# Convolution layer of a graph network: node data as three bf16 parts for the expansion matmuls

## The edit

The array of node rows is kept as three bf16 parts: the value rounded to bf16, the rest rounded to bf16, and what is then left. The three are made in `prepare`: ScalarE's copy out of PSUM writes the first part, VectorE subtracts it from PSUM into fp32, ScalarE copies that into the second, VectorE subtracts again into the third. The turned one-hot is written as bf16. Each expansion becomes three bf16 matmuls that add up in one PSUM bank. The masks of the maxima (`pen`, `pent`) are stored in bf16, and to make room some tiles of `prepare` are laid into the array of sums, which is not in use at that time.

```diff
+        self.h = scratch[:, 4500:4500 + G * P].rearrange("p (g n) -> p g n", g=G)
+        self.left = scratch[:, 0:2 * G * 322].rearrange("p (b g f) -> p b g f", b=2, g=G)
...
-    ohT = ph.sb("ohT", [P, OHB, 2, P], BF16 if gat else F32)
+    ohT = ph.sb("ohT", [P, OHB, 2, P], BF16 if gat or conv else F32)
...
                     for u in range(2):
                         behind(pe, s("logits"), 2 * n - 3 + u)
                         pe.nop(nofuse=True)
-                        pe.matmul(ex_ps[:, 2 * (n % 2) + u, 0:F], ohT[:, n % OHB, u, :], mine, start=True, stop=True
-                                  ).then_inc(s("ex"), 1)
+                        for k in range(3):
+                            last = pe.matmul(ex_ps[:, 2 * (n % 2) + u, 0:F], ohT[:, n % OHB, u, :], mine[:, k * F:(k + 1) * F],
+                                             start=(k == 0), stop=(k == 2))
+                        last.then_inc(s("ex"), 1)
...
         d.norm_vector(v, ch, i, d.group(self.T.xs, i), self.h, "ln").then_inc(s("h"), 1)
+        if i:
+            self.rest(v, i - 1)
         v.wait_ge(s("qT_ps"), i + 1)
...
         last.then_inc(s("qT"), 1)
+        if i:
+            self.low(v, i - 1)
...
+    def part(self, i, k):
+        return self.T.nd322[:, i * G:(i + 1) * G, k, :]
+
+    def rest(self, v, i):
+        v.wait_ge(self.s("high"), i + 1)
+        v.tensor_tensor(self.left[:, i % 2], self.pt[:, 0:G, 0:322], self.part(i, 0), ALU.subtract
+                        ).then_inc(self.s("rest"), 1)
+
+    def middle(self, a, i):
+        a.wait_ge(self.s("rest"), i + 1)
+        a.copy(self.part(i, 1), self.left[:, i % 2]).then_inc(self.s("middle"), 1)
+
+    def low(self, v, i):
+        v.wait_ge(self.s("middle"), i + 1)
+        v.tensor_tensor(self.part(i, 2), self.left[:, i % 2], self.part(i, 1), ALU.subtract).then_inc(self.s("low"), 1)
 
     def tensor(self, pe, i):
         pe.wait_ge(s("h"), i + 1)
+        if i:
+            pe.wait_ge(s("rest"), i)
...
         last.then_inc(s("td_ps"), 1)
-        pe.wait_ge(s("td"), i + 1)
...
         a.dma_start(rows_of(self.table, i), self.h).then_inc(s("h_out"), 16)
+        if i:
+            self.middle(a, i - 1)
...
-        a.copy(self.T.nd322[:, i * G:(i + 1) * G, :], pt[:, 0:G, 0:322]).then_inc(s("td"), 1)
+        a.copy(self.part(i, 0), pt[:, 0:G, 0:322]).then_inc(s("high"), 1)
...
-    T.pen = c.sb("pen", [4 * ROW, NCH + 1, P + 1])
-    T.pent = c.sb("pent", [1, NCH + 1, 2, ROW])
+    T.pen = c.sb("pen", [4 * ROW, NCH + 1, P + 1], BF16)
+    T.pent = c.sb("pent", [1, NCH + 1, 2, ROW], BF16)
...
-    T.nd322 = c.sb("nd322", [P, NB, 322], stack=nodes)
+    T.nd322 = c.sb("nd322", [P, NB, 3, 322], BF16, stack=nodes)
```

More of the change, by code:

```diff
@@ L141, in bcast, with prepare @@
     return ap.unsqueeze(axis).to_broadcast(shape)
-def prepare(c, T, x_in, heads_in, dst_rows, pairs, W, table):
+def prepare(c, T, x_in, heads_in, dst_rows, pairs, W, table, scratch):
     nc = c.nc
@@ L184, in prepare @@
     dstf = ph.sb("dstf", [P, QK, HALO])
-    relf = ph.sb("relf", [P, QK, GE])
-    srcf = ph.sb("srcf", [P, QK, GE])
+    relf, srcf = [scratch[:, 5140 + k * QK * GE:5140 + (k + 1) * QK * GE].rearrange("p (k e) -> p k e", k=QK)
+                  for k in range(2)]
     rel_b = ph.sb("rel_b", [P, QK, GE], BF16)
     newf = ph.sb("newf", [P, QK, GE + 1])
-    penf = ph.sb("penf", [P, QK, GE + 1])
+    penf = ph.sb("penf", [P, QK, GE + 1], BF16)
     later = dstf[:, :, 0:GE]
@@ L194, in prepare @@
     pt = ph.ps("pt", [P, 8, 512])
-    node_in = NodeIn(c, T, ph, pt, W, table)
-    d_pen = c.dram("d_pen", [2 * QN, P + 1])
+    node_in = NodeIn(c, T, ph, pt, W, table, scratch)
+    d_pen = c.dram("d_pen", [2 * QN, P + 1], BF16)
     d_meta = c.dram("d_meta", [QN, 6])
@@ L339, in _ @@
             ch.link(v.tensor_copy(dstf[:], gp[:, :, :, 1]))
-            v.tensor_tensor(relf[:], dstf[:, :, 1:GE + 1], bcast(blk128[:], [P, QK, GE], 2), ALU.subtract
+            v.tensor_tensor(relf, dstf[:, :, 1:GE + 1], bcast(blk128[:], [P, QK, GE], 2), ALU.subtract
                             ).then_inc(s("relf"), 1)
             v.wait_ge(s("relf"), 1)
-            v.tensor_scalar(rel_b[:], relf[:], 255.0, None, ALU.min).then_inc(s("rel_b"), 1)
-            v.tensor_copy(srcf[:], gp[:, :, 1:GE + 1, 0]).then_inc(s("srcf"), 1)
+            v.tensor_scalar(rel_b[:], relf, 255.0, None, ALU.min).then_inc(s("rel_b"), 1)
+            v.tensor_copy(srcf, gp[:, :, 1:GE + 1, 0]).then_inc(s("srcf"), 1)
             ch.link(v.tensor_tensor(newf[:], dstf[:, :, 1:GE + 2], dstf[:, :, 0:GE + 1], ALU.not_equal))
@@ L383, in _ @@
                 node_in.vector(v, in_ch, i)
+            node_in.rest(v, NG - 1)
+            node_in.low(v, NG - 1)
         @block.scalar
@@ L388, in _ @@
                 node_in.scalar(a, i)
+            node_in.middle(a, NG - 1)
             a.wait_ge(s("h_out"), 16 * NG)
@@ L1051, with __init__ @@
 class NodeIn:
-    def __init__(self, c, T, ph, pt, W, table):
+    def __init__(self, c, T, ph, pt, W, table, scratch):
         self.d = Dense(c, T, "in", ph=ph, pt=pt)
@@ L1060, in __init__ @@
         sb = ph.sb
-        self.h = sb("h", [P, G, P])
+        self.h = scratch[:, 4500:4500 + G * P].rearrange("p (g n) -> p g n", g=G)
         self.wq, self.bq, self.kx = sb("wq", [P, 2 * P]), sb("bq", [P, 2]), sb("kx", [P, 2, 161])
-        self.qT = sb("qT", [P, G, 2, P])
+        self.qT = scratch[:, 3220:3220 + 2 * G * P].rearrange("p (g m n) -> p g m n", g=G, m=2)
+        self.left = scratch[:, 0:2 * G * 322].rearrange("p (b g f) -> p b g f", b=2, g=G)
     def weights(self, sp):
@@ L1072, in vector @@
         reuse(v, s("hT_ps"), i)
-        d.norm_vector(v, ch, i, d.group(self.T.xs, i), self.h[:], "ln").then_inc(s("h"), 1)
+        d.norm_vector(v, ch, i, d.group(self.T.xs, i), self.h, "ln").then_inc(s("h"), 1)
+        if i:
+            self.rest(v, i - 1)
         v.wait_ge(s("qT_ps"), i + 1)
@@ L1103, in scalar @@
         a.wait_ge(s("h"), i + 1)
-        a.dma_start(rows_of(self.table, i), self.h[:]).then_inc(s("h_out"), 16)
+        a.dma_start(rows_of(self.table, i), self.h).then_inc(s("h_out"), 16)
+        if i:
+            self.middle(a, i - 1)
         a.wait_ge(s("hT_ps"), i + 1)
@@ L1966, in build @@
     nodes = ExitStack()
-    T.nd322 = c.sb("nd322", [P, NB, 322], stack=nodes)
-    prepare(c, T, A["x"], A["heads"], A["dst_rows"], A["pairs"], A, tab[128])
-    message_pass(c, T, "conv", "conv", 2, 160, 161, 322, tab[128], T.nd322[:], acc[:], attr=A["attr"])
+    T.nd322 = c.sb("nd322", [P, NB, 3, 322], BF16, stack=nodes)
+    prepare(c, T, A["x"], A["heads"], A["dst_rows"], A["pairs"], A, tab[128],
+            acc[:].rearrange("p b f -> p (b f)"))
+    message_pass(c, T, "conv", "conv", 2, 160, 161, 322, tab[128], T.nd322[:].rearrange("p b k f -> p b (k f)"), acc[:], attr=A["attr"])
     nodes.close()
```

## The computation

```python
h = jnp.maximum(_layernorm(x), 0.0)
q = (h @ Wq.T + bq).reshape(n, H, C)          # n = 3125, H = 2, C = 128
k = (h @ Wk.T + bk).reshape(n, H, C)
v = (h @ Wv.T + bv).reshape(n, H, C)
e = (edge_attr @ We.T).reshape(-1, H, C)      # 32 attributes per edge
alpha = jnp.sum(q[dst] * (k[src] + e), axis=-1) / jnp.sqrt(C)
amax = segment_max(alpha, dst)
ex = jnp.exp(alpha - amax[dst])
w = ex / (segment_sum(ex, dst)[dst] + 1e-16)
agg = segment_sum((v[src] + e) * w[:, :, None], dst)
# mean over heads, skip path, layer norm, feed-forward, layer norm
```

## Where the time went without the edit

| | |
|---|---|
| median of 3 runs | 8887.56 us (8884.08 to 8900.87) |
| profiled execution | 8901.44 us, span 8899.7 us |
| PE / PEld / DVE / ACT / POOL busy | 56% / 42% / 52% / 60% / 58% of the span |
| preparation | first 111 us |
| convolution's message pass | 111 to about 1515 us |
| L809, expansion matmuls of this stage | 1708 records, 593.5 us busy, 471 ns mean |
| L820, scatter matmuls of this stage | 1708 records, 560.2 us busy, 455 ns mean |
| L929, messages on ScalarE | 1708 records, 589.2 us busy, 416 ns mean |
| L553, products and sums on VectorE | 1708 records, 452.7 us busy, 318 ns mean |

### One profiled run, no edit

The page is one execution under the profiler, slowest core; times in us unless marked ns, Lnnn a source line. Parts: engine busy times, 40 slices in busy tenths (PEclk is TensorE's granted clock), DMA queues, the critical chain, the costliest instruction groups (busy, mean ns, idle before and its releaser), DMA issues. The chain is left out here.

```text
span 8899.7 us, 129245 instructions
## 1 busy us (share of the span) xinstructions
PE 5015.1 (56%) x21094; PEld 3758.6 (42%) x21094; DVE 4589.3 (52%) x15579; ACT 5319.1 (60%) x14791; POOL 5188.4 (58%) x5195
## 2 busy tenths in 40 slices
PE   4888887445555635555634444544555554555565
PEld 2444444333333423333424343433555543454454
DVE  3666666434444624444533333364655665455555
ACT  1777776256666646666636666663666664566666
POOL 3556563266666456666546666635666663566664
PEclk7999999666766767777755555566676776677777
DMA  2222221134434334344322222201222222333332
GB/s 67 73 73 73 74 75 51 47 106 114 113 111 110 90 111 115 111 112 114 100 80 69 71 69 71 67 16 46 66 68 66 68 67 63 100 110 109 110 110 83
DMA packets 428333, 744.58 MB, mean 84 GB/s; under 512 B 207789, under 2 KB 248114, under 8 KB 427440
## 3 DMA queue, kind: packets, MB, share of 16 engines
q0 software_dynamic: 205312, 519.10, 22.6%
q1 hardware_dynamic: 218976, 215.57, 8.1%
q10 hardware_dynamic: 3280, 1.64, 0.1%
HBM read 718.36 MB, written 17.56 MB: 83 GB/s over the span
## 5 line engine op out<-in xcount | busy, mean ns | idle before, releaser
L476 POOL DMA_INDIRECT gat_ring<-tab,gat_ixb x2562 | 2570.1, 1003 | 1397.3 <-issue 798.2
L820 PE MATMUL gat_sc_ps<-gat_ring,gat_oh 128*128 128x264 f32 (+1 forms) x5124 | 1758.8, 495 | 521.2 <-issue 283.5
L912 ACT ACTIVATE gat_ohT<-gat_offT,one 128x256 bf16<-128x256 bf16 x1281 | 637.6, 498 | 1390.2 <-issue 1138.7
L820 PEld LDWEIGHTS gat_sc_ps<-gat_ring,gat_oh 128*128 128x128 f32 x5124 | 1159.4, 270 | 716.4 <-issue 590.2
L476 POOL DMA_INDIRECT conv_ring<-tab,conv_ixb x854 | 813.0, 952 | 658.8 <-issue 330.5
L476 POOL DMA_INDIRECT dot_ring<-tab,dot_ixb x854 | 833.0, 975 | 604.3 <-issue 262.2
L476 POOL DMA_INDIRECT gatv_ring<-tab,gatv_ixb x854 | 831.9, 974 | 507.1 <-issue 253.6
L618 DVE TENSOR_TENSOR acc<-acc,gat_sc_ps 128x264 f32 (+1 forms) x1281 | 489.7, 382 | 1236.0 <-PE gat_sc_ps L820 327.2
L898 ACT ACTIVATE gat_off<-iota,rel 128x128 bf16<-128x128 f32 x2562 | 868.0, 386 | 0.1
L609 DVE TENSOR_TENSOR gat_ring<-gat_ring,gat_p_sb 128x520 f32<-128x520 f32 (+1 forms) x1281 | 768.3, 600 | 4.1
L809 PE MATMUL conv_ex_ps<-nd,conv_ohT 128*128 x1708 | 593.5, 471 | 313.8 <-issue 113.4
(11 more groups left out here) (455 smaller groups left out, 10017.3 us busy)
## 6 DMA issues: line engine op xcount, KB each, us to landing
gat_rel_row<-d_rel SPq DMA_DIRECT2D x216, 384.0 KB
gat_ring<-tab,gat_ixb POOLq DMA_INDIRECT x2562
conv_rel_row<-d_rel SPq DMA_DIRECT2D x72, 384.0 KB
gatv_rel_row<-d_rel SPq DMA_DIRECT2D x72, 384.0 KB
dot_rel_row<-d_rel SPq DMA_DIRECT2D x72, 384.0 KB
conv_ring<-tab,conv_ixb POOLq DMA_INDIRECT x854
conv_ring<-in_attr SPq DMA_DIRECT2D x427, 32.0 KB
gatv_ring<-tab,gatv_ixb POOLq DMA_INDIRECT x854
```

Of the source, the lines that this page charges most:

```text
L476: gp.indirect_dma_start(out=ring[:, r, t, 0:width], out_offset=None, in_=table[:, :], in_offset=bass.IndirectOffsetOnAxis(ap=ixb[:, r, t:t ...
L820: last = pe.matmul(sc_ps[:, m % SCB, 0:F], oh[:, m % 4, u, :], rows, start=(u == 0), stop=(u == 1))
L912: a.activation(ohT[:, n % OHB].rearrange("p u e -> p (u e)"), offT[:, n % 2, :], ACT.Relu, bias=T.one[:], scale=-1.0).then_inc(s("ohT"), 1)
```

## On the chip

Change in run time: +0.25%.

The changed kernel takes 8917.87 us (median of 28 runs, 8905.81 to 8932.04), the kernel before 8896.04 us over 28 runs (8878.37 to 8915.91): a ratio of 1.0025, interval 1.0019 to 1.0032. It is slower by 22 us (0.25%), where 8820 us, a gain of some 70 us, was forecast.

What follows compares the result with a forecast made beforehand. The prediction took TensorE to set the pace of the convolution's message pass. From 8888 us it took 80 us saved there and added 14 us of preparation, giving about 8820 us, range 8750 to 8885 us.

Steps and rivals of the forecast that it cites:

- The saving on TensorE: Expansion in the message pass: six bf16 matmuls take 0.9 us, 0.35 us less per group, 150 us over 427 groups.
- TensorE sets the pace of the convolution's message pass: Convolution's message pass: TensorE, busy 81%, needs 2.5 us of some 3.25 us per group for expansion and scatter.
- close behind: Message pass: a gather pair, 2.5 us, comes close behind the loop in setting the time of a group.
- the loop through one-hot, expansion, scatter and messages: Message pass after the first 89 us: takes two groups, holds one expansion, so gives back only half the saving.
- The preparation: Before the message pass: extra subtraction and ScalarE copy, near 2.5 us per set, tail of 4 us, some 14 us in all.
- the 80 us of gain in the message pass: Message pass: 0.2 us saved per group over some 390 groups; up to 140 us if TensorE alone binds.
- The rival on the clock: Message pass: TensorE's clock falls to some 0.7, 3.7 us per group, kernel near 9050 us; chance of slower 0.10.

## Looking back

### Why the prediction was wrong

**The saving on TensorE was there, and a little smaller.** Six bf16 matmuls over 322 columns take 1.00 us, where four fp32 records took 1.25 us; 0.9 us had been estimated, from the price of a 161-column fp32 record. The expansion fell from 593.5 to 457.0 us busy.

**The step that failed: that TensorE sets the pace of the convolution's message pass, and that a pair of gathers, 2.5 us, is merely "close behind".** It was read from TensorE's 81% busy share. GpSimd's gathers start 1.25 us apart at best, 24 of them in a chunk of twelve groups take 30 us, and with 8 us of pauses they make up the 38 us of a chunk. The prediction took those pauses for slack. A shorter expansion did not fill them: before and after, exactly 252 gathers fit into the same 400 us, with TensorE busy 323 us in one and 295 us in the other. The main cause of the missing gain is the gathers, by their number. With every second gather left out, on another chip where the kernel before takes 9032.12 us, it took 8853.33 us and the changed one 8798.83 us: the change then gained 54.5 us, a group took 2.78 us without it and 2.60 us with it, and with all gathers 3.17 us in both. With all gathers but only half of their bytes nothing moved (a ratio of 1.0026 to the kernel before, 1.0025 for the change itself). The prediction had expected the loop through one-hot, expansion, scatter and messages to give back half of what the expansion saves; with the gathers halved it gave back 0.18 of 0.25 us.

**What the pauses do.** This part is read from traces; no run tests it by itself. While gathers run back to back, results of TensorE and VectorE are reported late to the engines that wait for them. In the 90 us that fill the ring, without a pause of GpSimd, a group took 11.2 us before and 16.8 us after the change, though the six matmuls themselves are drawn as 1.79 us. Later the held completions arrive in batches soon after GpSimd stops, and GpSimd itself waits for scatters among them. Places where two expansions complete within 80 ns number 34 before and 98 after the change; with every second gather left out there are none and one. So it seems that time won on TensorE is spent waiting for the next pause: VectorE's results held TensorE up for 30.3 us between 400 and 1400 us before the change, and for 97.2 us after it.

**A cost that the prediction left out: the number of matmuls.** Two per group became six (four records became six). On the chip where the kernel before takes 9032.12 us, the kernel with one matmul per expansion, which leaves out two of the three parts, took 8989.07 us; with the very same columns cut into three matmuls 9037.54 us, 48 us more, and the filling phase went back from 11.3 to some 16.8 us per group. Of this the change pays 5.4 us in the filling phase (one trace of each kernel). Whether in the steady state the number also cancels what the fewer columns win is not shown: there the cut matmuls kept TensorE itself busy 0.72 instead of 0.51 us per group, some 90 us over the stage, which can pay for the 48 us. That all engines get about one completion in 2.8 us while GpSimd does not pause fits the four kernels seen (VectorE's four products in 11.2 us, TensorE's six matmuls in 16.8 us), but it is a fit and not shown.

**The preparation was sized right.** 14 us were forecast for the splitting, 10 in the sets and 4 as a tail, and the stage began 14.6 us later (111.2 to 125.8 us), 9.5 in the sets and 5.1 behind them. With the second and third part not made the ratio to the kernel before fell from 1.0025 to 1.0008, about 15 us.

**The sum.** 14.6 us from the preparation, 5.4 us from the filling phase and 2 us over the rest of the stage are 22.1 us at its end; the kernels differ by 21.8 us. In place of the 80 us of gain in the message pass stands a loss of some 7 us.

**The rival on the clock did not come with this change.** The prediction's way to a slower kernel was a granted clock of some 0.7. In the steady state it went from 0.98 to 0.97. It did fall to 0.88 when only one matmul per expansion was left; the unchanged scatters then took 1.58 instead of 1.34 us per group, and that kernel was still faster than the changed one (0.9958 against 1.0025 of the kernel before).

**What stays open.** Why completions are held while GpSimd issues gathers is not settled. The Trainium skill, page "GPSIMD Engine Reference", section "Specifications", says that GpSimd shares its SBUF interfaces with VectorE and that they contend with VectorE instructions that have two SBUF inputs or run in a two-port performance mode. VectorE's products here read one SBUF and one PSUM operand, and TensorE's completions are held as well, so that rule does not cover what is seen. A wait of VectorE for GpSimd did show in the preparation of one run, where a cast beside a GpSimd memset took 6.45 instead of 0.69 us; nothing of the kind shows in the message pass, where a product lasts 0.32 us with all gathers and with half of them. Nor did a run slow the gathers down on purpose, to separate their own 30 us per chunk from the 8 us of pauses; and none separated GpSimd's time for a gather from the number of rows that it fetches.

### What to carry to other kernels

A busy share of 81% does not make an engine the one that sets the pace: in the same 400 us the 252 gathers at 1.25 us filled 315 us, 79%. Two engines so close call for a test before the faster one is built: take away half of one engine's work, whatever the result is worth, and see whether the other's saving comes through (54.5 us here, none with all gathers). A pause of an engine that waits for others is slack only if those others finish when the profile draws them as finished: compare the drawn end of a matmul with the start of the instruction that waits for it. Splitting a matmul into more and cheaper ones can cost by their number alone where another engine issues gathers without a break, as it did in the first 90 us here. And an edit that leaves work out can bring its own cost: the memset that stood in for two parts delayed another engine by 6 us.

### What the runs showed of the hardware that was not expected

- With GpSimd's gathers back to back (one per 1.25 us), three bf16 matmuls of 322 columns reported their end 8.3 us after their issue; in the steady state with pauses 1.6 and 2.6 us behind the drawn end, where two such places were followed.
- The fill of the ring went at 11.2 us per group with two fp32 matmuls, 11.3 us with two bf16 matmuls, and some 16.8 us with six, whether these had 322 or 108 columns.
- A gather occupied GpSimd for 0.94 us, with 0.30 us to the next, whether a row had 128 or 64 columns (74 against 53 GB/s in the window).
- With half of the gathers out, the granted clock was 1.00, with one matmul per expansion and all gathers 0.88.
- A VectorE cast of 128x1032 elements from int32 to fp32 took 6.45 us while a GpSimd memset of 13.54 us ran, and 0.69 us without it.
